# Moving stores and loads in SyncE's queue of a graph network's edge loop, and index gathers of 128 rows instead of 124

## The chip, the core and the metric

One core of one Trainium2 chip runs the whole program in one launch. The metric is device time of the launch in microseconds (us). A core has TensorE (PE) for matrix products, VectorE (DVE), ScalarE (ACT) and GpSimd (POOL), and SyncE (SP), which here only issues DMAs. Each engine has its own instruction stream and they meet in semaphores. Indirect gathers are issued by GpSimd, plain transfers by SyncE.

## The reference

A graph with N = 6250 nodes (F = 256 features, H = 4 heads of D = 64) and E = 200000 edges (src, dst), sorted by dst:

```python
h = relu(layernorm(x))
q, k, v = h @ Wq, h @ Wk, h @ Wv                      # (N, H, D)
e  = einsum('ehd,ehd->eh', k[src], q[dst]) / 16
a  = exp(e - segment_max(e, dst)[dst]);  a = a / segment_sum(a, dst)[dst]
rst = layernorm(segment_sum(v[src] * a, dst) + h) * g + b
x1 = x + layernorm(rst + ffn(rst)) * g + b            # ffn: 256 -> 1024 -> 256
h2 = relu(layernorm(x1));  xt = h2 @ weight           # (N, H, D)
al = softmax_heads(leaky_relu(al_l(xt)[src[:N]] + al_r(xt)[dst[:N]]))
x2 = x1 + sum over heads of al * xt[dst[:N]], repeated for each head
```

## The kernel before, in words

Nodes are tiled by R = 124 rows into NT = 51 tiles (windows). A group is G x P = 4 x 128 = 512 edges. A step s works on one group in one window, and there are 442 steps, taken as NP = 221 pairs (even and odd, h = 0 and 1). In an accumulator tile of 128 rows, rows 0 to 123 hold the sums of the window's nodes and rows 124 to 127 (R:P) the partial sums of the four parts of the step, which are stored to `part_tab` before the next step may overwrite them. Phases follow each other: schedule, feature (writes h_tab, kv_tab), edge, merge, node, output.

In the edge phase each engine runs a loop over pairs, six pairs per turn of a hardware loop. For pair i:

- SyncE loads for each step `meta` (indices), `nodes` (the edges' dst, broadcast to 128 partitions, four buffers) and `flags` (three buffers). For pair i-4 it waits for `acc_ready` and stores the four partial rows (line 599).
- GpSimd waits for `meta`, and for `pv_ready` six steps back (the slot in `kv` is free), and issues four gathers of 128 rows of 2 KB from kv_tab (line 617).
- VectorE: scan (656), equality of `nodes` with the window (628), scan (662), even accumulation of pair i-2 (691), shift (668), product with the gathered k (641) and its sum (645) for the even step, equality (634), product for the odd step (641), odd accumulation (698), equality (628), sum (645), equality (634).
- PE: line 749 brings q to the edges, 773 and 780 transpose, 757 sums the weighted v of a step; ScalarE: exponential (729) and the 32 products of v (711), which free a `kv` slot.

The even accumulation of pair i-2 waits for the odd store of the pair before, and the odd accumulation for the even store of its own pair:

```python
# accumulate_even                       # accumulate_odd
v.wait_ge(sums_ready, 2 * i - 3)        v.wait_ge(sums_ready, 2 * i - 2)
wait(v, part_out[1], 16 * (i - 2))      wait(v, part_out[0], 16 * (i - 1))
```

The node phase loops over tiles; SyncE loads h and x (lines 1105, 1111) and stores xt_tab and al_tab. Ahead of the loop it reads the indices of the first N edges, element by element, as [124, 51] tiles (lines 1114, 1115). GpSimd gathers 51 times 124 rows of 1040 bytes of xt_tab (line 1148) by dst; it may begin when the tiles that the indices need are stored. In the output phase GpSimd gathers 51 times 124 rows of 16 bytes from al_tab (line 1369), VectorE works on parts of seven tiles behind it (1385 to 1398), and SyncE stores them.

Of the kernel before, what the change touches and what calls it, by code (L numbers as in the profile page):

```python
# [5 lines left out]
i32 = mybir.dt.int32  # L6
i16 = mybir.dt.int16
ALU = mybir.AluOpType
# [3 lines left out]
P = 128  # L12
# [4 lines left out]
G = 4  # L17
# [40 lines left out]
def carve(arena, at, shape, dt=fp32):  # L58

    size = 1  # L60
    for n in shape[1:]:
        size *= n
    v = arena[0:shape[0], at:at + size]
    if dt is not fp32:
        v = v.bitcast(dt)
    if len(shape) == 3:
        v = v.rearrange("p (a b) -> p a b", b=shape[2])
    if len(shape) == 4:
        v = v.rearrange("p (a b c) -> p a b c", b=shape[2], c=shape[3])
# [429 lines left out]
def edge_phase(nc, T):  # L499
# [37 lines left out]
    with ExitStack() as ctx:  # L537
# [27 lines left out]
        def within(i, low, high):  # L565

            return not isinstance(i, int) or low <= i < high
# [6 lines left out]
        def windows(eng, i):  # L574

            even, odd = groups(eng, i)
            return tuple(eng.snap(w).with_bounds(min_val=0, max_val=NT) for w in (2 * i - even, 2 * i + 1 - odd))

        @block.sync
        def _(sp):  # L580
            def body(i, m, k):
                new, old = within(i, 0, NP), within(i, 4, NP + 4)
                if new:
                    ea = groups(sp, i)
                    for h in range(2):
                        s, u = 2 * i + h, 2 * m + h
                        wait(sp, local_ready, s - 2 * U + 1)
                        wait(sp, prod_ready, s - 2 * U + 1)
                        sp.sem_inc(load_begins, 1)
                        sp.dma_start(meta[:, u, :], T.meta_tab[:, bass.ds(ea[h] * (2 * G), 2 * G)]).then_inc(meta_in[u], 16)  # L590
                        wait(sp, hot_w_ready, s - NN + 1)
                        sp.dma_start(nodes[:, u % NN, :], T.dst_pad[bass.ds(ea[h] * EG, EG)].partition_broadcast(P)).then_inc(nodes_in[u % NN], 16)
                if old:
                    window = windows(sp, i - 4)
                for h in range(2):
                    if old:
                        s = 2 * (i - 4) + h
                        sp.wait_ge(acc_ready, s + 1)
                        sp.dma_start(T.part_tab[bass.ds(s * G, G), :], accF[R:P, bass.ds(window[h], 1), :].rearrange("p a f -> p (a f)")).then_inc(part_out[h], 16)
                    if new:  # L600
                        wait(sp, peak_ready, i - NF + 1)
                        sp.dma_start(flags[h * G * H:(h + 1) * G * H, m % NF, 0:P],
                                     T.flag_tab[bass.ds(ea[h] * G, G), :].unsqueeze(1).broadcast_to([G, H, P])).then_inc(flags_in[m % NF], 16)
            loop(sp, NP + 4, body)
            sp.wait_ge(part_out[0], 16 * NP)
            sp.wait_ge(part_out[1], 16 * NP)
# [399 lines left out]
def node_phase(nc, T):  # L1006
# [16 lines left out]
    attw = take([P, F])  # L1023
    gain, shift, b2 = take([R, F]), take([R, F]), take([R, F])
    b1, slope = take([P, KH]), take([P, KH])
    c.edge_src = take([R, NT], i32)
    c.edge_dst = take([R, NT], i32)
    last_dst, need = take([1, NT], i32), take([1, NT], i32)
    last_f = take([1, NT])
    rden = take([R, NT, H])  # L1030
# [11 lines left out]
    stA, stC, stD = take([R, 6]), take([R, 6]), take([R, 6])  # L1042
    mvA, mvC, mvD = take([R, 2]), take([R, 2]), take([R, 2])
    sdA, sdC, sdD, eps = take([R, 1]), take([R, 1]), take([R, 1]), take([R, 1])
    c.xg = take([R, NT, F + H])
    c.after = at
    assert at <= 52600, at
    ps = T.psum
# [9 lines left out]
    with ExitStack() as ctx:  # L1058
# [31 lines left out]

        @block.sync
        def _(sp):
            sp.dma_start(last_dst[0:1, 0:NT - 1], T.dst[0:(NT - 1) * R].rearrange("(t p) -> t p", p=R)[:, R - 1:R].rearrange("t p -> p t"),
                         allow_slow_non_contiguous=True).then_inc(last_in, 16)
            sp.dma_start(last_dst[0:1, NT - 1:NT], T.dst[N - 1:N].unsqueeze(0)).then_inc(last_in, 16)
            for tile, src in ((w1, T.W1.rearrange("(k p) n -> p k n", p=P)), (w2, T.W2.rearrange("(k p) n -> p k n", p=P)),
                              (wx[:, :, 0:F], T.weight.rearrange("(k p) n -> p k n", p=P)),
                              (att[:, 0, :], T.attn_r.rearrange("h d -> (h d)").partition_broadcast(P)),
                              (att[:, 1, :], T.attn_l.rearrange("h d -> (h d)").partition_broadcast(P)),
                              (gain, T.ln_g.partition_broadcast(R)), (shift, T.ln_b.partition_broadcast(R)), (b2, T.b2.partition_broadcast(R)),  # L1100
                              (b1, T.b1.rearrange("(k p) -> p k", p=P)), (slope, T.alpha.rearrange("(k p) -> p k", p=P))):
                sp.dma_start(tile, src, allow_slow_non_contiguous=True).then_inc(w_in, 16)

            def load_h(t, b):
                sp.dma_start(hin[:, b, :], T.h_tab[bass.ds(t * R, R), :]).then_inc(h_in[b], 16)

            def load_x(t, b):
                if isinstance(t, int) and t == NT - 1:
                    sp.dma_start(xin[0:TAIL, b, :], T.x[t * R:N, :]).then_inc(x_in[b], 16)
                else:  # L1110
                    sp.dma_start(xin[:, b, :], T.x[bass.ds(t * R, R), :]).then_inc(x_in[b], 16)
            load_h(0, 0)
            load_h(1, 1)
            sp.dma_start(c.edge_src, T.src[0:NT * R].rearrange("(t p) -> p t", p=R), allow_slow_non_contiguous=True).then_inc(idx_in, 16)
            sp.dma_start(c.edge_dst, T.dst[0:NT * R].rearrange("(t p) -> p t", p=R), allow_slow_non_contiguous=True).then_inc(idx_in, 16)
            sp.wait_ge(x_clear, 1)

            def body(j, b, turn):
                if window(j, -2):
                    sp.wait_ge(summed, j + 1)  # L1120
                    load_h(j + 2, b)
                if window(j, 2):
                    wait(sp, x2_ready, j - 3)
                    load_x(j - 2, b)
                if window(j, 4):
                    sp.wait_ge(xt_ready, j - 3)
                    store(j - 4, b)
# [12 lines left out]
        def _(pool):  # L1140

            pool.wait_ge(idx_in, 32)
            pool.wait_ge(need_ready, 1)
            for t in range(NT):
                tiles = pool.value_load(need[0:1, t:t + 1], min_val=1, max_val=NT)
                pool.wait_ge(xt_stored, tiles)
                pool.sem_inc(gather_begins, 1)
                pool.indirect_dma_start(out=c.xg[:, t, :], out_offset=None, in_=T.xt_tab[:, :],  # L1148
                                        in_offset=bass.IndirectOffsetOnAxis(ap=c.edge_dst[:, t:t + 1], axis=0)).then_inc(c.xg_in[t // PER_PART], 16)

        @block.vector
        def _(v):
# [18 lines left out]
                    link(nc.vector.tensor_reduce(wx[:, k, F + d * H:F + (d + 1) * H], attw.rearrange("p (h d) -> p h d", h=H), AX, ALU.add))  # L1171


            v.wait_ge(last_in, 32)
            link(nc.vector.tensor_copy(last_f, last_dst))
            link(nc.vector.tensor_scalar(last_f, last_f, 0.5, 1.0 / R, ALU.add, ALU.mult))
            link(nc.vector.tensor_scalar(last_f, last_f, 0.5, ROUND, ALU.add, ALU.add))
# [170 lines left out]
def output_phase(nc, T):  # L1348

    c = T.c  # L1350
    at = c.after
    al = carve(T.arena, at, [R, NT, H]); at += NT * H
    sc = carve(T.arena, at, [R, NT, H]); at += NT * H
    mx = carve(T.arena, at, [R, NT]); at += NT
    mixed = carve(T.arena, at, [R, NT, D]); at += NT * D
    assert at <= 52600, at
    xg = c.xg
    accF = c.acc[0:R].rearrange("p (t f) -> p t f", f=H * W)
    with ExitStack() as ctx:  # L1359
        def sem(name):  # L1360
# [12 lines left out]
        def _(v):  # L1373
            done = [0]

            def link(ins):
                done[0] += 1
                ins.then_inc(link_sem, 1)
                v.wait_ge(link_sem, done[0])
            for k in range(PARTS):  # L1380
# [1 line left out]
                s, m = sc[:, ts, :], mx[:, ts]  # L1382
                v.wait_ge(rows_in[k], 16 * (ts.stop - ts.start))
                v.wait_ge(c.xg_in[k], 16 * (ts.stop - ts.start))
                link(nc.vector.tensor_tensor(s, al[:, ts, :], xg[:, ts, F:F + H], ALU.add))  # L1385
                link(nc.vector.scalar_tensor_tensor(s, s, 0.01, s, ALU.mult, ALU.max))  # L1386
                link(nc.vector.tensor_reduce(m, s, AX, ALU.max))  # L1387
                nc.vector.tensor_tensor(s, s, bcast(m.unsqueeze(2), 2, H), ALU.subtract).then_inc(shifted, 1)  # L1388
# [51 lines left out]
```

## Time and profile before

| what | value |
|---|---|
| time, median of 3 runs | 3451.4 us (3447.14 to 3457.93) |
| the profiled execution | 3468.69 us, span 3466.9 us |
| PE / VectorE / ScalarE / GpSimd busy | 75% / 74% / 66% / 55% of the span |
| granted TensorE clock, mean | 0.918 |
| edge phase | about 225 to 2665 us |
| last store of the output | at the end of the span |

Busy shares are means over phases with different limits. The profile counts no instruction that only issues a DMA or waits as busy, so SyncE has no share; its issues are seen in the timeline as SPq. A wait is put down to what came last. Times inside the execution are counted from the start of its span.

### The profile page before, as it was taken

The page shows a single profiled execution, that of the slowest core. Times are in us where ns is not written, and L with a number is a line of the kernel's source. Part 1 is how long each engine was busy: PE and PEld are TensorE (multiplying, and loading weights), DVE is VectorE, ACT ScalarE, POOL GpSimd, SP SyncE. Part 2 cuts the span into 40 slices and gives each one's busy share as a digit, 9 for nine tenths or more (in the row PEclk, how much of TensorE's full clock was granted, in tenths as well). Part 3 has the DMA queues.
Part 4 walks back from the last instruction along what each step waited for, and adds up shares of the span by engine and source line. Part 5 has one row for each costly group of instructions (what it writes and reads, how often), then busy time and mean ns, then how long its engine had stood idle before and what let it go on. Part 6 is the DMA issues. An engine that isn't in the chain of part 4 may idle for free. (4 is left out here: it accounts for less than half of the span.)

```text
span 3466.9 us, 67578 instructions
## 1 busy us (share of the span) xinstructions
PE 2602.0 (75%) x11254; PEld 1972.5 (57%) x11255; DVE 2578.7 (74%) x4888; ACT 2274.4 (66%) x9423; POOL 1902.6 (55%) x1884
## 2 busy tenths in 40 slices
PE   2977777777777777777777777777777387899960
PEld 1545555555555555555555555555554266788850
DVE  7347777777777777777777777777786777788865
ACT  0337777777777777777777878777786005577740
POOL 1037767777767777767777777777673001500017
PEclk9999999999999999999999999999998558999985
DMA  6457777777777777777777777777775503511113
GB/s 154 136 164 225 228 214 218 224 217 219 218 215 218 215 216 224 216 217 222 218 220 216 220 219 229 222 214 215 206 224 126 76 26 52 104 45 44 45 27 76
DMA packets 381007, 605.35 MB, mean 175 GB/s; under 512 B 138710, under 2 KB 259412, under 8 KB 380776
## 3 DMA queue, kind: packets, MB, share of 16 engines
q0 software_dynamic: 150416, 470.42, 46.1%
q1 hardware_dynamic: 224139, 127.98, 14.9%
q10 hardware_dynamic: 6400, 6.40, 0.8%
q14 instruction: 37, 0.30, 0.0%
q8 instruction: 15, 0.25, 0.0%
HBM read 560.72 MB, written 43.72 MB: 174 GB/s over the span
## 5 line engine op out<-in xcount | busy, mean ns | idle before, releaser
L617 POOL DMA_INDIRECT arena<-kv_tab,arena x1768 | 1735.0, 981 | 692.0 <-issue 487.9
L711 ACT ACTIVATE arena<-arena 128x64 f32<-128x64 f32 x7072 | 1735.1, 333 | 7.2
L749 PE MATMUL psum<-arena 128*128 (+1 forms) x3536 | 968.5, 421 | 196.9 <-DVE arena L641 147.6
L749 PEld LDWEIGHTS psum<-arena 128*128 128x128 f32 x3536 | 689.1, 205 | 350.6 <-issue 250.4
L757 PE MATMUL psum<-arena 128*128 128x260 f32 x3536 | 848.0, 388 | 25.1 <-ACT arena L711 24.8
L757 PEld LDWEIGHTS psum<-arena 128*128 128x128 f32 x3536 | 657.0, 190 | 179.5 <-issue 69.1
L645 DVE TENSOR_REDUCE arena<-arena 128x16 f32<-128x1024 f32 x442 | 537.4, 1216 | 7.6
L641 DVE TENSOR_TENSOR arena<-arena,psum 128x1024 f32<-128x1024 f32 x442 | 533.6, 1207 | 11.4 <-DMA arena<-kv_tab,arena 11.4
L698 DVE SCALAR_TENSOR_TENSOR arena<-arena,psum 128x260 f32 x221 | 107.1, 485 | 531.8 <-DMA part_tab<-arena 431.8
L729 ACT ACTIVATE arena<-psum 128x32 f32<-128x32 f32 x221 | 50.3, 228 | 521.5 <-PE psum L780 521.4
L773 PE MATMUL psum<-arena 128*40 128x128 f32 x221 | 60.0, 271 | 334.7 <-DVE arena L645 334.5
L634 DVE TENSOR_TENSOR arena<-arena 128x512 f32<-128x512 f32 x442 | 301.4, 682 | 0.0
L1369 POOL DMA_INDIRECT arena<-al_tab,arena x51 | 77.1, 1511 | 366.5 <-PEq L1359 351.3
L773 PEld LDWEIGHTS psum<-arena 128*40 128x40 f32 x221 | 21.8, 99 | 416.5 <-issue 416.4
L1148 POOL DMA_INDIRECT arena<-xt_tab,arena x51 | 66.5, 1303 | 303.7 <-issue 303.4
L628 DVE TENSOR_SCALAR arena<-arena 128x512 f32<-128x512 int16 x442 | 217.9, 493 | 10.6 <-DMA arena<-dst_pad 10.4
L1317 PE MATMUL psum<-arena 128*128 128x124 f32 x1632 | 193.9, 278 | 6.4 <-ACT arena L1300 6.4
L1317 PEld LDWEIGHTS psum<-arena 128*128 128x128 f32 x1632 | 190.2, 194 | 13.6 <-ACT arena L1300 7.5
L1330 PE MATMUL psum<-arena 128*124 128x256 f32 x816 | 187.7, 384 | 0.0
L1277 ACT ACTIVATE arena<-psum,arena 128x124 f32<-128x124 f32 x408 | 155.7, 382 | 16.0 <-PE psum L1317 16.0
L1330 PEld LDWEIGHTS psum<-arena 128*124 128x124 f32 x816 | 150.7, 190 | 21.7
L1278 ACT ACTIVATE arena<-psum,arena 128x124 f32<-128x124 f32 x408 | 158.3, 388 | 0.0
(201 smaller groups left out, 2249.6 us busy)
## 6 DMA issues: line engine op xcount, KB each, us to landing
arena<-dst_pad SPq DMA_DIRECT2D x442, 128.0 KB
arena<-kv_tab,arena POOLq DMA_INDIRECT x1768
kv_tab<-arena SPq DMA_DIRECT2D x51, 224.0 KB
arena<-meta_tab SPq DMA_DIRECT2D x442, 4.0 KB, 2.9
arena<-flag_tab SPq DMA_DIRECT2D x442, 8.0 KB
part_tab<-arena SPq DMA_DIRECT2D x442, 4.1 KB
xt_tab<-arena SPq DMA_DIRECT2D x1, 6422.8 KB, 72.9
xt_tab<-arena SPq DMA_DIRECT2D x51, 125.9 KB
```

Source lines behind the costliest of these rows:

```text
L617: pool.indirect_dma_start(out=kv[:, u % U, g, :], out_offset=None, in_=T.kv_tab[:, :], in_offset=bass.IndirectOffsetOnAxis(ap=meta[:, u, g ...
L628: nc.vector.tensor_scalar(hot_w[:, h, :], nodes[:, u % NN, :], c.win_nodes[:, bass.ds(s, 1)], None, ALU.is_equal).then_inc(hot_w_ready, 1)
L634: nc.vector.tensor_tensor(hot_e[:, u % NE3, :, :], bcast(c.iota[:, 0:P].unsqueeze(1), 1, G), bcast(local.unsqueeze(2), 2, P), ALU.is_equal ...
L641: nc.vector.tensor_tensor(prod[:, :, :], kv[:, u % U, :, 0:F], qe[h], ALU.mult).then_inc(prod_ready, 1)
L645: nc.vector.tensor_reduce(score[:, b, h * G * H:(h + 1) * G * H], prod[:, :, :].rearrange("p g (h d) -> p (g h) d", h=H), AX, ALU.add).the ...
L711: o = nc.scalar.activation(pv[:, b, g, h, 0:D], kv[:, u % U, g, F + h * D:F + (h + 1) * D], ACT.Copy, scale=pv[:, b, g, h, D:W])
L749: o = nc.tensor.matmul(qe[h][:, g, :], hot_w[:, h, g * P:(g + 1) * P], qw, start=True, stop=True)
L757: o = nc.tensor.matmul(sums[h], hot_e[:, u % NE3, g, :], pv[:, b, g, :, :].rearrange("p h w -> p (h w)"), start=(g == 0), stop=(g == G - 1))
L1277: nc.scalar.activation(above[:, k, :], hid_ps[k], ACT.Relu, bias=b1[:, k:k + 1])
L1278: nc.scalar.activation(below[:, k, :], hid_ps[k], ACT.Relu, bias=b1n[:, k:k + 1], scale=-1.0).then_inc(halves, 1)
L1317: m = nc.tensor.matmul(hid_ps[n], w1[:, k, n * P:(n + 1) * P], rstT[:, k, :], start=(k == 0), stop=(k == KF - 1))
L1330: m = nc.tensor.matmul(ffn_ps, hid[:, b, n, :], w2[:, n, :], start=(n == 0), stop=(n == KH - 1))
```

## The change

Two parts. In the edge phase's SyncE loop the order within a turn becomes: even store of pair i-4; metadata of both steps of pair i and nodes of the even step; odd store of pair i-4; flags of both steps, nodes of the odd step. Before, metadata and nodes of both steps came first, then even store, flags, odd store, flags. No transfer is added or dropped, and no wait.

In the node and output phases the index tiles and the targets of the two gathers grow from 124 to 128 partitions, so each gather has 128 rows; the rows 124 to 127 hold the edges that the next tile has too, and are not used. The four extra index rows come by two more element-wise loads; the last dst of each tile comes by one load instead of two.

```diff
             def body(i, m, k):
                 new, old = within(i, 0, NP), within(i, 4, NP + 4)
+                if old:
+                    window = windows(sp, i - 4)
+                    store(0)
                 if new:
                     ea = groups(sp, i)
-                    for h in range(2):
-                        (wait local_ready, prod_ready) load meta[h]
-                        (wait hot_w_ready)             load nodes[h]
+                    load_meta(0)
+                    load_meta(1)
+                    load_nodes(0)
                 if old:
-                    window = windows(sp, i - 4)
-                for h in range(2):
-                    if old: (wait acc_ready) store[h]
-                    if new: (wait peak_ready) load flags[h]
+                    store(1)
+                if new:
+                    load_flags(0)
+                    load_flags(1)
+                    load_nodes(1)
...
-    c.edge_src = take([R, NT], i32)
-    c.edge_dst = take([R, NT], i32)
+    c.edge_src = take([P, NT], i32)
+    c.edge_dst = take([P, NT], i32)
...
-    c.xg = take([R, NT, F + H])
+    c.xg = take([P, NT, F + H])
...
-            sp.dma_start(last_dst[0:1, 0:NT - 1], T.dst[0:(NT - 1) * R]...)
-            sp.dma_start(last_dst[0:1, NT - 1:NT], T.dst[N - 1:N].unsqueeze(0))
+            sp.dma_start(last_dst, T.dst[P - R:P - R + NT * R]...)
...
-            sp.dma_start(c.edge_src, T.src[0:NT * R]...)
-            sp.dma_start(c.edge_dst, T.dst[0:NT * R]...)
+            for tile, lst in ((c.edge_src, T.src), (c.edge_dst, T.dst)):
+                sp.dma_start(tile[0:R, :], lst[0:NT * R]...)
+                sp.dma_start(tile[R:P, :], lst[R:(NT + 1) * R]...[0:P - R])
...
-            pool.wait_ge(idx_in, 32)
+            pool.wait_ge(idx_in, 64)
...
-    al = carve(T.arena, at, [R, NT, H]); at += NT * H
+    al = carve(T.arena, at, [P, NT, H]); at += NT * H
```

## Rows read from the trace of the kernel before

**Rows 1.** Windows: start:end, length; each engine's busy us (x); PEclk, DMA share, GB/s

```profile
300.00:350.00 50.00, 39.60 (x163) 29.80 (x162) 38.92 (x60) 39.48 (x171) 38.15 (x39) 0.97 0.78 228
1000.00:2000.00 1000.00, 773.30 (x3104) 575.78 (x3105) 769.31 (x1191) 781.95 (x3368) 714.48 (x730) 0.96 0.74 218
```

**Rows 2.** Waits, 1000 to 2000 us: who <- for whom: total us, times, longest

```profile
DVE arena L698 <- DMA part_tab<-arena: 202.7, 84, 3.8
...
POOL arena L617 <- ACT arena L711: 76.0, 81, 3.1
```

**Rows 3.** Waits of SyncE's queue, 1000 to 2000 us

```profile
SPq L599 <- DVE arena L698: 250.3, 91, 4.2
```

**Rows 4.** Timeline of one pair: start us, length us, instruction [idle before]

```profile
1503.96 0.48 DVE L698 SCALAR_TENSOR_TENSOR arena<-arena,psum 128x260 f32 x1 [2.02 <-DMA part_tab<-arena]
...
1504.89 0.29 SPq L599 DMA_DIRECT2D part_tab<-arena  x1
...
1505.38 0.72 SPq L602 DMA_DIRECT2D arena<-flag_tab  x1
...
1507.61 0.48 DVE L691 SCALAR_TENSOR_TENSOR arena<-arena,psum 128x260 f32 x1
1507.67 0.39 SPq L590 DMA_DIRECT2D arena<-meta_tab  x1
...
1508.32 0.38 SPq L592 DMA_DIRECT2D arena<-dst_pad  x1
...
1509.69 0.35 SPq L592 DMA_DIRECT2D arena<-dst_pad  x1
...
1511.24 0.35 SPq L599 DMA_DIRECT2D part_tab<-arena  x1
1511.44 3.76 PE L757 MATMUL psum<-arena 128*128 128x260 f32 x16
...
1514.93 0.49 DVE L698 SCALAR_TENSOR_TENSOR arena<-arena,psum 128x260 f32 x1 [2.53 <-DMA part_tab<-arena]
```

**Rows 5.** Timeline of VectorE's accumulations where the loads have ended

```profile
2632.09 0.48 DVE L691 SCALAR_TENSOR_TENSOR arena<-arena,psum 128x260 f32 x1
2638.27 0.48 DVE L698 SCALAR_TENSOR_TENSOR arena<-arena,psum 128x260 f32 x1 [1.39 <-PE psum L757]
2642.13 0.48 DVE L691 SCALAR_TENSOR_TENSOR arena<-arena,psum 128x260 f32 x1 [0.48 <-DMA part_tab<-arena]
```

**Rows 6.** Timeline at the start of the edge phase: a node load, its user

```profile
231.05 0.35 SPq L592 DMA_DIRECT2D arena<-dst_pad  x1
...
235.24 0.49 DVE L628 TENSOR_SCALAR arena<-arena 128x512 f32<-128x512 int16 x1 [4.85 <-DMA arena<-dst_pad]
```

**Rows 7.** Waits of GpSimd, 350 to 1000 us, then 2000 to 2640 us

```profile
POOL arena L617 <- ACT arena L711: 47.1, 52, 2.9
...
POOL arena L617 <- ACT arena L711: 43.2, 42, 3.1
```

**Rows 8.** Timeline: two gathers from kv_tab and an equality beside the first

```profile
1506.01 1.38 POOL L617 DMA_INDIRECT arena<-kv_tab,arena  x1 [0.30 <-issue]
...
1506.82 0.45 DVE L628 TENSOR_SCALAR arena<-arena 128x512 f32<-128x512 int16 x1
...
1507.69 0.95 POOL L617 DMA_INDIRECT arena<-kv_tab,arena  x1 [0.30 <-issue]
```

**Rows 9.** Timeline of GpSimd, output phase: two of 51 gathers

```profile
3362.42 1.28 POOL L1369 DMA_INDIRECT arena<-al_tab,arena  x1 [0.31 <-issue]
...
3375.09 3.00 POOL L1369 DMA_INDIRECT arena<-al_tab,arena  x1 [0.30 <-issue]
```

**Rows 10.** Line 1148: count, ns min/median/max, first and last start

```profile
L1148 POOL DMA_INDIRECT arena<-xt_tab,arena x51: 1281/1283/1512, 2927.9 to 3008.3; - x51
```

**Rows 11.** Waits, 2927 to 3012 us

```profile
DVE arena L1263 <- DMA arena<-in_x: 13.2, 2, 9.3
```

**Rows 12.** Waits, 2840 to 2960 us

```profile
DVE arena L1206 <- DMA arena<-h_tab: 6.6, 1, 6.6
```

More of the change, by code:

```diff
@@ L582, in body, with store, load_meta @@
                 new, old = within(i, 0, NP), within(i, 4, NP + 4)
+                def store(h):
+                    s = 2 * (i - 4) + h
+                    sp.wait_ge(acc_ready, s + 1)
+                    sp.dma_start(T.part_tab[bass.ds(s * G, G), :], accF[R:P, bass.ds(window[h], 1), :].rearrange("p a f -> p (a f)")).then_inc(part_out[h], 16)
+                def load_meta(h):
+                    s, u = 2 * i + h, 2 * m + h
+                    wait(sp, local_ready, s - 2 * U + 1)
+                    wait(sp, prod_ready, s - 2 * U + 1)
+                    sp.sem_inc(load_begins, 1)
+                    sp.dma_start(meta[:, u, :], T.meta_tab[:, bass.ds(ea[h] * (2 * G), 2 * G)]).then_inc(meta_in[u], 16)
@@ new lines, in load_nodes, with load_flags @@
+                def load_nodes(h):
+                    s, u = 2 * i + h, 2 * m + h
+                    wait(sp, hot_w_ready, s - NN + 1)
+                    sp.dma_start(nodes[:, u % NN, :], T.dst_pad[bass.ds(ea[h] * EG, EG)].partition_broadcast(P)).then_inc(nodes_in[u % NN], 16)
+                def load_flags(h):
+                    wait(sp, peak_ready, i - NF + 1)
+                    sp.dma_start(flags[h * G * H:(h + 1) * G * H, m % NF, 0:P],
+                                 T.flag_tab[bass.ds(ea[h] * G, G), :].unsqueeze(1).broadcast_to([G, H, P])).then_inc(flags_in[m % NF], 16)
@@ L583, in body @@
+                if old:
+                    window = windows(sp, i - 4)
+                    store(0)
                 if new:
                     ea = groups(sp, i)
-                    for h in range(2):
[L586 to L592, printed above, removed]
@@ L593, in body @@
-                if old:
-                    window = windows(sp, i - 4)
-                for h in range(2):
[L596 to L603, printed above, removed]
+                    load_meta(0)
@@ L1092, in _ @@
         def _(sp):
-            sp.dma_start(last_dst[0:1, 0:NT - 1], T.dst[0:(NT - 1) * R].rearrange("(t p) -> t p", p=R)[:, R - 1:R].rearrange("t p -> p t"),
+            sp.dma_start(last_dst, T.dst[P - R:P - R + NT * R].rearrange("(t p) -> t p", p=R)[:, R - 1:R].rearrange("t p -> p t"),
                          allow_slow_non_contiguous=True).then_inc(last_in, 16)
-            sp.dma_start(last_dst[0:1, NT - 1:NT], T.dst[N - 1:N].unsqueeze(0)).then_inc(last_in, 16)
             for tile, src in ((w1, T.W1.rearrange("(k p) n -> p k n", p=P)), (w2, T.W2.rearrange("(k p) n -> p k n", p=P)),
@@ L1113, in _ @@
             load_h(1, 1)
-            sp.dma_start(c.edge_src, T.src[0:NT * R].rearrange("(t p) -> p t", p=R), allow_slow_non_contiguous=True).then_inc(idx_in, 16)
-            sp.dma_start(c.edge_dst, T.dst[0:NT * R].rearrange("(t p) -> p t", p=R), allow_slow_non_contiguous=True).then_inc(idx_in, 16)
+            for tile, lst in ((c.edge_src, T.src), (c.edge_dst, T.dst)):
+                sp.dma_start(tile[0:R, :], lst[0:NT * R].rearrange("(t p) -> p t", p=R), allow_slow_non_contiguous=True).then_inc(idx_in, 16)
+                sp.dma_start(tile[R:P, :], lst[R:(NT + 1) * R].rearrange("(t p) -> p t", p=R)[0:P - R], allow_slow_non_contiguous=True).then_inc(idx_in, 16)
             sp.wait_ge(x_clear, 1)
@@ L1171, in _ @@
                     link(nc.vector.tensor_reduce(wx[:, k, F + d * H:F + (d + 1) * H], attw.rearrange("p (h d) -> p h d", h=H), AX, ALU.add))
-            v.wait_ge(last_in, 32)
+            v.wait_ge(last_in, 16)
             link(nc.vector.tensor_copy(last_f, last_dst))
@@ L1356, in output_phase @@
     assert at <= 52600, at
-    xg = c.xg
+    xg = c.xg[0:R]
     accF = c.acc[0:R].rearrange("p (t f) -> p t f", f=H * W)
@@ L1384, in _ @@
                 v.wait_ge(c.xg_in[k], 16 * (ts.stop - ts.start))
-                link(nc.vector.tensor_tensor(s, al[:, ts, :], xg[:, ts, F:F + H], ALU.add))
+                link(nc.vector.tensor_tensor(s, al[0:R, ts, :], xg[:, ts, F:F + H], ALU.add))
                 link(nc.vector.scalar_tensor_tensor(s, s, 0.01, s, ALU.mult, ALU.max))
```

## The prediction

> **What bounds the kernel now.** I read the stretches first. The edge phase runs from about 225 to 2665 us, two thirds of the span, and is uniform: between 1000 and 2000 us no engine is full (VectorE 77%, GpSimd 71%), and 730 gathers at eight to a pair of steps are 91.25 pairs, so one pair takes 10.96 us [rows 1]. A loop in which nobody is full is bound by a chain of waits. In the waits of the same stretch the reader should look at two rows: VectorE idles 202.7 us in front of the odd accumulation (line 698) until a part store has landed, and GpSimd idles 76.0 us for a kv slot that ScalarE has not freed [rows 2]. The second is a follower: the gathers could go faster, but their consumers are late. The queue of SyncE waits only for line 698, 250.3 us in that stretch, that is 2.7 us in each pair, and never for the even accumulation (line 691), so SyncE comes late to the even store and early to the odd one [rows 3].
>
> The timeline of one pair shows the ring. The even accumulation starts at 1507.61 and ends at 1508.09, but SyncE is then issuing metadata and node loads, and the even store goes out only at 1511.24. It is seen as landed at 1514.93, 3.7 us later, where line 698 starts; it had idled 2.53 us, since 1512.40. A lap earlier the end of line 698 (1504.44) is followed 0.45 us later by the odd store (1504.89), then flags, the next pair's loads, the even store, and so on round [rows 4]. So the ring is SyncE's order plus the landing of the even store, and the change cuts it.
>
> **The even store, directly behind its accumulation.** In the new order SyncE meets the even store before the loads. From the odd accumulation's end I add what it has to issue, with spacings of [rows 4]: store after 0.45, flags after another 0.49, second flags about 0.9 later, its end 0.73, the second node load 0.3 later and 0.4 long, the register loads for the windows 1.20 (end of the second node load, 1510.04, to 1511.24). That is about 4.5 us. The even accumulation ends 3.65 us after the odd one (1504.44 to 1508.09); with the 0.45 of a semaphore, SyncE could have issued at 4.1. It is late by some 0.4 us instead of 2.7. The store starts at about 0.85 us behind the accumulation's end and lands by 3.7 us more, at 4.6. What is late next is the partial sum: the odd product sum on PE (line 757, first 8 of the 16 matmuls that start at 1511.44 and take 3.76 us) ends near 1513.3, 5.2 us behind the even accumulation's end. So the store has 0.6 us to spare and line 698 waits for PE.
>
> What that gives can be read off a place where the loads are over already: in the drain, line 698 at 2638.27 waits 1.39 us for PE instead of 2.2 to 2.5 for a store, and even accumulations stand 10.04 us apart (2632.09 to 2642.13) [rows 5]. The loop of VectorE and PE alone is therefore about 10.0 us, with a floor of 1.4 us idle; the 84 store waits average 2.4 us [rows 2]. The granted clock is 0.96 there [rows 1], and the pairs with low clock are longer; estimate 10.0 to 10.3 with them.
>
> **The odd store.** It is issued 0.45 us behind line 698, as before, but behind two metadata loads and one node load. Those end, at 0.35 + 1.57 (group registers, 1506.10 to 1507.67) + 0.65 + 0.65 + 0.4 = 3.6 us behind the start of the even store, before line 698 ends, so SyncE stands waiting for it as now. The next even accumulation needs its landing: 3.65 to 3.9 us behind line 698's end, against 0.45 + about 2.7 to 3.2. In the drain this wait shows once as 0.48 us [rows 5]. It costs nothing if the period is 10.4; if it shows in each pair it costs up to 0.5.
>
> **Loads moved.** Metadata of pair i now goes out some 2.4 us behind an even accumulation instead of 0.4 us ahead of its end (1507.67 against 1508.09) [rows 4]. If GpSimd is the bound, the gathers of that pair take 10.4 us and must have landed for the products two laps further on, so they begin at about 2 x 10.4 + 3 - 4 - 10.4 = 9 us behind the same accumulation; the metadata, even with the 3.7 us of a store's landing, are there at 6. Price nothing; bound, if GpSimd ran ahead as far as now, 0.3 us a pair. The first node load goes out near 3.7 us behind the even accumulation; a node load issued at 231.05 was usable at 235.24, 4.2 us [rows 6]; it is due at the next pair's first equality, about 9 us behind. The second one has a whole lap. Both nothing; without that cover each microsecond of lateness would stand in every pair. SyncE's work per pair does not change (10.96 less 2.7 of waiting is 8.2 us), so its queue fits in 10 us.
>
> **What is late next.** GpSimd. Its pace without being blocked can be measured twice: 39 gathers in 50 us from 300 to 350 us, when slots were free, is 1.28 us each or 10.26 a pair [rows 1]; and the long stretches without the waits for ScalarE, where each of these rows holds also the 0.30 us that every gather takes to issue: 76.0 less 81 x 0.30 = 51.7; 47.1 less 52 x 0.30 = 31.5; 43.2 less 42 x 0.30 = 30.6 [rows 2, 7]. 948.3 us for 91.25 pairs is 10.39 a pair. That is above 10.0 to 10.3, so GpSimd becomes the bound, and what is to be had is the sum of these waits: 51.7 + 31.5 + 30.6 = 114 us. The DMA engines carried 228 GB/s at a share of 0.78 in the unblocked stretch [rows 1] and need about 230: no bound.
>
> **Sharper look at that pace.** The gather at 1506.01 took 1.38 us instead of 0.95, and the equality of VectorE (line 628) ran from 1506.82 to 1507.27 in it [rows 8]. The mean is 0.979 (714.48 over 730) [rows 1]; by the clean 0.95 that is 0.03 x 8 = 0.23 us a pair now. I keep the measured pace. [...]
>
> **Gathers of 128 rows.** The closing phase is GpSimd's: 51 gathers from al_tab, 124 rows of 16 bytes, 1.28 us each and 0.30 between, with stretched ones (3.00) beside VectorE's work [rows 9]. The xt gathers, 124 rows of 1040 bytes, have the same 1.28 (median) [rows 10]. Size does not matter, so what sets 1.28 against the 0.95 of the kv gathers [rows 8] is probably the shape, 124 against 128 rows. Nearest row: 0.95. Gain 0.33 x 51 = 17 us, all on the path, since seven gathers still take longer (7 x 1.25 plus stretches of 2.4) than VectorE's part of some 8 us. Other end: four more rows at 1.28/124 each, 2 us lost. The xt gathers lie beside the node loop and end long before it; denser, they could lengthen the stall for in_x (13.2 us now) [rows 11]: taken as nothing, bounds -10 to +10. At the start of the node phase SyncE issues two element-wise index loads more and one less; h_tab's load behind them already costs 6.6 us of VectorE [rows 12]. The additions are 408 elements beside 12648: +2, bounds 0 to +8.
>
> **Sum.** -114 - 17 + 2 = -129 us. The profiled execution (3468.7 us, span 3466.9) becomes 3340; it lay 17 above the median of the runs, so for a median of 3451.4 I say 3322.
>
> **Rivals.** (1) GpSimd bounds at about 10.4 a pair, forecast: 3300 to 3345 (index gathers without gain: 3341). Chance 0.63. (2) The wait goes only half: the odd store in front of line 691, or PE at low clock, keeps the pair at 10.65. For it: the 0.48 in the drain [rows 5]; against it: the 0.6 us to spare, and that line 698 now waits for a store, not for PE, in 84 of 91 pairs [rows 2]. (10.96 - 10.65) x 221 = 69, with the tail 84: 3367. Chance 0.20. [...] Chance 0.07, of which 0.02 has no gain. (4) Slower: the even store now leaves right behind the flags and the second node load and lands late. The ring is then 4.5 + landing + 0.5 us; with 3.7 it is 8.7, and it passes 10.96 only from a landing of 6.0 us up. At 7 us a pair takes 12.0: +230, near 3665. Nothing near 6 shows. Chance 0.04. (5) Loads are so late behind a waiting SyncE that nothing is won: within 10 us. Chance 0.03. The remaining 0.03 is quicker than forecast: GpSimd at a clean 10.0 a pair would give 3322 - 0.39 x 221 = 3236, but the PE and VectorE loop stops it near 3290.
>
> **Numbers.** A measurement here tells about 0.3%, 10 us, from no change. Faster 0.91 (cases 1, 2, the gaining part of 3, and the quicker one), same 0.03, slower 0.06. The range takes (1), (2) and half of (3): 3285 to 3385.
>
> **What would show it.** Right: line 698 waits for PE at 1.0 to 1.5 us, almost never for part_tab; GpSimd waits for ScalarE nearly nothing; VectorE begins to wait for kv_tab at line 641; a pair is 10.4; SyncE waits for both lines 691 and 698; al gathers at 0.95. Wrong: waits of line 691 for part_tab above 0.3 us a pair (rival 2), a gather mean above 1.0 us (3), line 698 behind part_tab with landings above 5 us (4), waits for meta_tab or dst_pad (5).

## The result, and the profile after

The changed kernel takes 3358.1 us (median, 3352.1 to 3365.9) against 3454.7 (3447.1 to 3461.6): ratio 0.972, 95% interval 0.969 to 0.975. Forecast was 3322, range 3285 to 3385. The same kernel measured again later, on a chip where the kernel before took 3469.3, gave 3337.4, ratio 0.961 (0.958 to 0.964); what made the two differ is told below.

The profiled execution has a span of 3360.2 us against 3466.9. Cut at the first kv gather, the end of the last odd accumulation, the first load of the node phase and the first al gather, it reads:

| stage, us | before | after | difference | forecast |
|---|---|---|---|---|
| edge | 2435.5 | 2310.0 | -125.5 | -114 |
| merge | 188.3 | 188.5 | +0.2 | 0 |
| node | 509.4 | 538.0 | +28.6 | +2, and 0 (-10 to +10) for the xt gathers |
| output | 106.1 | 95.6 | -10.5 | -17 |

The spans differ by 106.7 us where 129 were forecast. The edge phase gave 11.5 us more than its term, the output phase 6.5 less, and the node phase lost 26.6 more than its term.

First the edge phase of the changed kernel, in one window (columns as in [rows 1]):

```profile
1000.00:2000.00 1000.00, 774.92 (x3278) 585.25 (x3277) 820.41 (x1253) 827.49 (x3563) 765.01 (x771) 1.00 0.78 230
```

771 gathers are 96.4 pairs, 10.38 us each (forecast 10.39, before 10.96). The waits in that stretch answer to [rows 2] (line 658 is the old 641, 715 the old 698, 708 the old 691, 634 the old 617):

```profile
DVE arena L658 <- DMA arena<-kv_tab,arena: 165.6, 96, 2.5
...
DVE arena L708 <- DMA part_tab<-arena: 5.5, 13, 0.7
...
POOL arena L634 <- ACT arena L728: 4.9, 16, 0.3
```

The 202.7 us in front of the odd accumulation are gone. VectorE now idles in front of the product of the odd step, until the gather has landed, 1.7 us a pair. GpSimd waits for nobody: about 0.30 us stands in front of every gather, and over the whole edge phase the longest of these gaps is 0.32 us (3.14 before). In the kernel before, the gaps added up to 676.8 us, now to 538.6. SyncE's queue, against [rows 3]:

```profile
SPq L587 <- DVE arena L715: 221.5, 96, 3.1
SPq L587 <- DVE arena L708: 0.2, 1, 0.2
```

and one pair in the timeline, against [rows 4]:

```profile
1509.02 0.45 DVE L708 SCALAR_TENSOR_TENSOR arena<-arena,psum 128x260 f32 x1
...
1510.22 0.34 SPq L587 DMA_DIRECT2D part_tab<-arena  x1
...
1511.86 1.10 SPq L594 DMA_DIRECT2D arena<-meta_tab  x2
...
1514.53 1.22 DVE L658 TENSOR_TENSOR arena<-arena,psum 128x1024 f32<-128x1024 f32 x1 [1.88 <-DMA arena<-kv_tab,arena]
...
1515.67 0.48 DVE L715 SCALAR_TENSOR_TENSOR arena<-arena,psum 128x260 f32 x1
```

The even store starts 0.75 us behind its accumulation's end (1509.47 to 1510.22) instead of 3.15, and long before line 715 wants it. The granted clock in the edge phase went from 0.96 to 1.00. PE's longest idle in front of line 790 (the old 773) fell from 3.1 to 2.0 us beside it; no run tested whether the one made the other, and order only, below, has 1.1 us there at a clock of 0.99.

Then the node phase, waits from 2800 to 2900 us, against [rows 11]:

```profile
DVE arena L1281 <- DMA arena<-in_x: 41.3, 2, 33.3
...
ACT arena L1323 <- DMA al_tab<-arena: 17.6, 1, 17.6
```

Within the time of the 51 xt gathers of 128 rows (2804.9 to 2869.8) the node loop comes to a stop: VectorE stands 33.3 us in one wait for x. SyncE's own queue shows it too; one store issue takes 14.61 us instead of 0.3:

```profile
2826.89 17.13 SPq L1128 DMA_DIRECT2D arena<-in_x  x1
2844.23 14.61 SPq L1152 DMA_DIRECT2D xt_tab<-arena  x1
2859.03 8.96 SPq L1153 DMA_DIRECT2D al_tab<-arena  x1
```

In the output phase a clean gather is down from 1.28 to 0.95 us, as forecast ([rows 9]). Of the 51, 12 are stretched where 18 were before, but they are stretched further: together 16.6 us over the clean time instead of 12.1. Three lines of that phase:

```profile
3277.11 1.97 POOL L1387 DMA_INDIRECT arena<-al_tab,arena  x1 [0.30 <-issue]
...
3280.09 2.03 DVE L1416 TENSOR_TENSOR arena<-arena 124x1792 f32<-124x1792 f32 x1
...
3280.64 2.30 POOL L1387 DMA_INDIRECT arena<-al_tab,arena  x1 [0.30 <-issue]
```

### The profile page after: what moved, and what is told of

Same layout as the page of the kernel before. It is cut to its first block and busy times, and to the rows that moved or that the text cites. A ratio compares the mean times of both kernels' runs of the same rounds, so it can differ in the third digit from the quotient of the medians.

```text
span 3360.2 us, 67579 instructions
## 1 busy us (share of the span) xinstructions
PE 2510.8 (75%) x11254; PEld 1923.7 (57%) x11255; DVE 2601.0 (77%) x4888; ACT 2275.1 (68%) x9423; POOL 1888.3 (56%) x1884
## 5 line engine op out<-in xcount | busy, mean ns | idle before, releaser
L766 PE MATMUL psum<-arena 128*128 (+1 forms) x3536 | 888.5, 395 | 248.0 <-DVE arena L658 197.4
L766 PEld LDWEIGHTS psum<-arena 128*128 128x128 f32 x3536 | 641.5, 191 | 386.0 <-issue 304.3
L774 PE MATMUL psum<-arena 128*128 128x260 f32 x3536 | 831.6, 386 | 7.7 <-ACT arena L728 7.6
L774 PEld LDWEIGHTS psum<-arena 128*128 128x128 f32 x3536 | 656.2, 190 | 145.6 <-issue 26.6
L1387 POOL DMA_INDIRECT arena<-al_tab,arena x51 | 64.5, 1265 | 410.0 <-PEq L1377 394.8
L645 DVE TENSOR_SCALAR arena<-arena 128x512 f32<-128x512 int16 x442 | 232.2, 525 | 12.1 <-DMA arena<-dst_pad 11.7
L1166 POOL DMA_INDIRECT arena<-xt_tab,arena x51 | 49.7, 975 | 303.3 <-SPq L1149 288.1
L1335 PEld LDWEIGHTS psum<-arena 128*128 128x128 f32 x1632 | 191.5, 196 | 13.4 <-ACT arena L1318 7.2
L1348 PE MATMUL psum<-arena 128*124 128x256 f32 x816 | 188.3, 384 | 0.0
L1276 DVE SCALAR_TENSOR_TENSOR arena<-arena 128x124 f32<-128x124 f32 x408 | 129.0, 345 | 37.2 <-ACT arena L1296 35.2
```

The lines of the kernel that those rows point to most:

```text
L645: nc.vector.tensor_scalar(hot_w[:, h, :], nodes[:, u % NN, :], c.win_nodes[:, bass.ds(s, 1)], None, ALU.is_equal).then_inc(hot_w_ready, 1)
L766: o = nc.tensor.matmul(qe[h][:, g, :], hot_w[:, h, g * P:(g + 1) * P], qw, start=True, stop=True)
L774: o = nc.tensor.matmul(sums[h], hot_e[:, u % NE3, g, :], pv[:, b, g, :, :].rearrange("p h w -> p (h w)"), start=(g == 0), stop=(g == G - 1))
L1335: m = nc.tensor.matmul(hid_ps[n], w1[:, k, n * P:(n + 1) * P], rstT[:, k, :], start=(k == 0), stop=(k == KF - 1))
L1348: m = nc.tensor.matmul(ffn_ps, hid[:, b, n, :], w2[:, n, :], start=(n == 0), stop=(n == KH - 1))
```

## The experiments

Twelve runs. All stages are measured as above, from each one's profiled execution; the gather means are those of the kv gathers from 1000 to 2000 us.

| kernel | time (ratio to before, 95%) | edge | gather mean, ns | node | output |
|---|---|---|---|---|---|
| order only | 3319.7 (0.961, 0.958 to 0.964) | 2278.8 | 966 | 507.9 | 106.2 |
| rows only | 3486.4 (1.008, 1.005 to 1.010) | 2432.6 | 986 | 538.2 | 95.5 |
| xt 124 | 3317.3 (0.959, 0.956 to 0.962) | 2298.9 | 976 | 509.2 | 95.5 |
| paced | 3313.0 (0.959, 0.955 to 0.962) | 2292.8 | 971 | 497.1 | 95.5 |
| spread | 3311.9 (0.956, 0.954 to 0.959) | 2297.1 | 973 | 496.5 | 95.5 |
| slow rows | 3357.3 (0.970, 0.966 to 0.973) | 2309.9 | 993 | 542.8 | 95.6 |
| three | 3233.6 (0.934, 0.932 to 0.936) | 2182.4 | 969 | 537.3 | 95.6 |
| other form | 3341.3 (0.965, 0.963 to 0.966) | 2291.4 | 977 | 539.3 | 95.5 |
| late store | 3341.3 (0.962, 0.958 to 0.966) | 2289.6 | 976 | 536.9 | 95.5 |
| slower rows | 3327.6 (0.958, 0.954 to 0.962) | 2292.9 | 982 | 522.8 | 95.8 |
| after again | 3337.4 (0.961, 0.958 to 0.964) | 2289.7 | 979 | 538.9 | 95.7 |
| paced again | 3300.8 (0.951, 0.948 to 0.954) | 2288.4 | 981 | 496.8 | 95.6 |

The first four were measured together, then the next four, then the last four; each set of four shares its runs of the kernel before (medians 3463.2, 3465.6 and 3469.3). Spread gathers other rows of xt_tab than the reference wants, and three leaves out a quarter of the edges' rows.

**Each part alone.** The first takes SyncE's new body into the kernel before, the second puts the old body back into the changed kernel.

```diff
             def body(i, m, k):
                 new, old = within(i, 0, NP), within(i, 4, NP + 4)
-                ...   # loads of both steps, even store, flags, odd store, flags
+                ...   # even store, loads, odd store, flags, loads   (order only; rows only is the reverse)
```

> The kernel before with the new order of SyncE's queue alone; all gathers of the node and output phases keep 124 rows. Theory A (the order cuts the ring of SyncE and the even store, and GpSimd's gathers bound the edge phase at 10.38 us a pair; the rows of 128 lose in the node phase what they win in the output phase): edge phase 125 us shorter, node and output phases as before, time 3454.7 - 125 = 3330. Rival B (the node phase of the changed kernel is slower because the edge phase ends earlier or leaves something behind, not by the rows): node phase 28 us longer here too, 3358. In both the edge phase is at 10.4 us a pair, with the odd accumulation no longer waiting for part_tab.

> The changed kernel with the old order of SyncE's queue; the gathers of the node and output phases have 128 rows. Theory A: edge phase as before (10.96 us a pair), node phase 28 us longer, output phase 10 us shorter, time 3454.7 + 18 = 3473. Rival B (rows are harmless, the node phase was disturbed by the order): 3454.7 - 10 = 3444.

Order only: node and output phases are those of before within 1.5 us, so B is out. Its edge phase is 157 us shorter than the one before and 31 shorter than the changed kernel's with the same SyncE code, which A had not expected. Rows only: +28.8, -10.6, and an edge phase as before. The rows of 128 as they stand are a loss of 18 us by the stages and of 23 us by the medians (3486.4 against 3463.2).

**Which of the rows.** The xt gathers back at 124 rows:

```diff
-                pool.indirect_dma_start(out=c.xg[:, t, :], ... ap=c.edge_dst[:, t:t + 1] ...
+                pool.indirect_dma_start(out=c.xg[0:R, t, :], ... ap=c.edge_dst[0:R, t:t + 1] ...
```

> The changed kernel, but the 51 gathers from xt_tab have 124 rows again; those from al_tab keep 128, and so do the index loads. Theory A (what costs the node phase is the xt gathers of 128 rows alone): the stall for x loads shrinks from 41 to about 13 us and the store wait of 18 us goes, time 3358 - 27 = 3331. Rival C (the extra index loads disturb the loop's first loads and that sets off the stall): 3358 within 5.

The node phase is 509.2 us. Theory A holds. The extra index loads (rival C) cost about 2 us at the start of the phase: the first store of xt_tab comes 68.6 us behind the phase's first load (68.3 in the changed kernel) instead of 66.3.

**Pace, or each gather.**

```diff
                 pool.wait_ge(xt_stored, tiles)
+                pool.wait_ge(xt_stored, 4 * t // 5 + 1)
```

> The changed kernel, but the xt gather of tile t waits until 4t/5 + 1 tiles are stored, so the 51 gathers of 128 rows are spread over most of the node loop instead of standing back to back. Theory D (the stall comes from the gathers' rate: they all read the rows of the first few nodes faster than the DMA engines can deliver them, and the node loop's own loads queue up behind): the stall goes altogether, also the 15 us that the kernel before lost, time 3358 - 41 = 3317. Rival E (each gather of 128 rows disturbs the loop by itself, whenever it comes): the loss is spread and stays, 3358 within 8.

497.1 us: the stall goes altogether, with the 12 us that the kernel before lost by it. Rival E falls.

**Why they block.** The edges are sorted by dst and the first 2505 belong to node 0, so the first 20 gathers read one row 128 times each. The index tile is replaced by the partition number, and the gathers begin when two tiles are stored:

```diff
+            link(nc.vector.tensor_copy(c.spread[:, :], bcast(c.part[:, 0:1], 1, NT)))
...
+                pool.wait_ge(xt_stored, 2)
...
-                                        in_offset=bass.IndirectOffsetOnAxis(ap=c.edge_dst[:, t:t + 1], axis=0))
+                                        in_offset=bass.IndirectOffsetOnAxis(ap=c.spread[:, t:t + 1], axis=0))
```

> The changed kernel, but the 51 xt gathers of 128 rows use the row numbers 0 to 127 instead of the edges' dst, so the 128 rows of a gather are all different (its output phase therefore mixes other rows than the reference's; no work is left out). Their number, size and pace stay. Theory D1 (the stall comes from 128 reads of the same row, node 0, 1, ... of a list sorted by dst): node loop without the stall, node phase about 497 us as in the paced run, time 3358 - 41 = 3317. Rival D2 (any 51 gathers of 128 rows in 64 us stop the node loop): node phase 538 us, time 3358.

496.5 us at nearly the same pace: the 51 starts take 65.9 us (2800.4 to 2866.3) against 64.0. D1 holds and D2 falls. Windows of the changed kernel in its stall, then of this one (the last two columns are DMA share and GB/s):

```profile
2815.00:2825.00 10.00, 9.76 (x65) 8.62 (x64) 9.08 (x33) 7.27 (x27) 7.66 (x8) 1.00 1.02 85
2825.00:2835.00 10.00, 7.56 (x52) 6.74 (x50) 1.64 (x5) 2.71 (x10) 7.56 (x9) 1.00 0.96 90
```

```profile
2815.00:2825.00 10.00, 10.00 (x70) 8.98 (x69) 9.24 (x34) 6.84 (x25) 7.58 (x8) 1.00 0.62 150
2825.00:2835.00 10.00, 9.76 (x70) 8.85 (x69) 8.99 (x35) 6.97 (x26) 7.85 (x8) 1.00 0.61 143
```

With one row read over and over the DMA engines are busy at 0.96 to 1.02 with 85 to 90 GB/s; with different rows they carry 143 to 150 at 0.61 to 0.62. The trace's packets say where the time goes: a gather of 128 rows is 32 packets of 4160 bytes, four rows each, and such a packet takes 0.57 us (median) in the changed kernel and 0.18 us in this one. So the share near 1 in the stall stands for packets that take long, and not for many bytes.

**Pace or shape.** Two fillers of GpSimd between the xt gathers:

```diff
+                nc.gpsimd.memset(T.arena[:, TOP - 112 * (t + 1):TOP - 112 * t], 0.0)                      # slow rows
...
+                nc.gpsimd.memset(T.arena[:, TOP - 300:TOP], 0.0).then_inc(filled, 1)                       # slower rows
+                pool.wait_ge(filled, t + 1)
                 pool.indirect_dma_start(out=c.xg[:, t, :], ...
```

> The changed kernel with a small memset of GpSimd (128 x 112) between the xt gathers, so that the gathers of 128 rows come at about the pace that those of 124 rows had (1.59 us each). Theory P (pace decides: 1.25 against 1.59 us): node phase near the 509 us of the gathers of 124 rows, time about 3330. Rival S (the shape decides: 128 rows lie on the queues in another way than 124): node phase 538 us, time 3358. In between if both count.

> The changed kernel with a longer memset of GpSimd (128 x 300) ahead of each xt gather of 128 rows and a wait for its end, so that they come every 1.6 to 1.8 us, as slowly as those of 124 rows did or slower. Theory P (pace decides): node phase 500 to 512 us, time about 3328. Rival S (the shape decides: 128 rows reach the queues in another way than 124 do): node phase 530 us or more, time 3350 to 3360.

The first filler slowed the gathers only to one in 1.36 us (67.8 us for 50 intervals), too little to tell: inconclusive at 542.8. The second brought 1.63 us, a little slower than the 1.61 of 124 rows, and the node phase was 522.8: between both bounds, so neither theory alone. Pace gives back about 16 of 29 us; some 14 remain at equal pace. What makes that part was not isolated: the filler itself may be in it, since with the first one the node phase was 4 to 5 us longer than without.

The two shapes do lie differently on the DMA engines, and the packets of GpSimd's queue show it. A 16-byte al gather of 128 rows is 16 packets of 128 bytes, that is 16 shares of eight rows. One of 124 rows is 4 packets of 496 bytes, four shares of 31 rows, and 12 more packets of 124 bytes that carry no row. The xt gathers divide in the same way, and at equal pace a packet of four rows takes 0.62 us (median) in the gathers of 128 rows and 0.30 in those of 124. What sets the number of shares, no run shows; 124 and 128 rows are the only two shapes here.

**What bounds the edge phase.** A gather fewer in each step, with the fourth quarter of each slot set to zero once:

```diff
-                    for g in range(G):
+                    for g in range(G - 1):
...
-                v.wait_ge(kv_in[u % U], 64 * (turn6 + 1))
+                v.wait_ge(kv_in[u % U], 48 * (turn6 + 1))
...
+            nc.vector.memset(kv[:, :, G - 1, :], 0.0).then_inc(edge_set, 1)
```

> The changed kernel with three of the four kv gathers of each step; the fourth quarter of the slot is set to zero once and read as such, so a quarter of the edges counts as zero. Everything else in the edge phase runs as before. Theory G (GpSimd's issue is the bound of the edge phase now, and behind it stands the loop of VectorE and PE at 10.0 to 10.1 us): 10.1 us a pair, edge phase 221 x 0.27 = 60 us shorter than the changed kernel's 2310, time 3298. Rival F (something else holds 10.38, the SyncE lap or PE): edge phase within 10 us of 2310. If the loop were much shorter than I think, GpSimd at three quarters would allow 7.8 us a pair.

G holds in kind: 613 gathers in 1000 us, six a pair, are 9.79 us, 0.3 below my floor of 10.1. This run takes away a quarter of the gathers' traffic too (191 GB/s instead of 230), so alone it does not tell issue from traffic; what does is that GpSimd's gathers stand back to back in the changed kernel. The wait that is left is PE's, 1.37 us a pair, as in the drain of [rows 5]:

```profile
DVE arena L715 <- PE psum L775: 139.3, 102, 1.4
```

**Stretched gathers.** Runs with the same edge code differ by 31 us in that phase (2278.8 to 2310.0). GpSimd's own time explains it: in all of them no gap in front of a gather is above 0.32 us, and the edge phase less the time inside the 1768 gathers is 558 to 561 us. So GpSimd bounds every one of them, and a pair takes eight times the mean gather and 0.305 us: 10.17 us at 966 ns (order only), 10.38 at 992 (changed kernel). What is left to explain is the mean. VectorE's equality of nodes and window got another form:

```diff
-                nc.vector.tensor_scalar(hot_w[:, h, :], nodes[:, u % NN, :], c.win_nodes[:, bass.ds(s, 1)], None, ALU.is_equal)
+                nc.vector.tensor_tensor(hot_w[:, h, :], nodes[:, u % NN, :], bcast(c.win_nodes[:, bass.ds(s, 1)], 1, EG), ALU.is_equal)
```

> The changed kernel with VectorE's equality of nodes and window (two a pair) as a tensor-tensor form with the window's number repeated, instead of the tensor-scalar form. [...] Rival M (the stretched gathers come from the DMA queues' load): gather mean stays at 0.99, pair 10.38, time 3358; or slower, if the longer equality falls into VectorE's chain, by up to 221 x 0.4 = 88 us.

If the tensor-scalar form made the stretch, the mean would have come back to 0.95 us and the time to 3303. It did not: the mean is 977 ns, inside the spread of the kernels with the old form, and the time 3341.3; gathers are stretched beside the new form too (which takes 0.68 us, mean from 1000 to 2000 us, where the old one takes 0.53):

```profile
1509.94 0.68 DVE L651 TENSOR_TENSOR arena<-arena 128x512 f32<-128x512 f32 x1
...
1510.32 1.12 POOL L634 DMA_INDIRECT arena<-kv_tab,arena  x1 [0.30 <-issue]
...
1510.90 0.65 DVE L645 TENSOR_TENSOR arena<-arena 128x512 f32<-128x512 int16 x1
```

M predicted 10.38 a pair; it is 10.24 (781 gathers). Two loops meet there: GpSimd has only two longer gaps in the whole phase, 1.9 us together, and VectorE waits for PE 134.2 us in 1000 (line 715 for line 774), its floor of 1.37 us a pair.

The operation to look at is the other equality, line 651 (634 in the kernel before), which compares two tiles in SBUF. It ends at 1510.62 above, and the gather ends 0.82 us later, at 1511.44. In [rows 8] it is the same, with this line in front:

```profile
1505.89 0.68 DVE L634 TENSOR_TENSOR arena<-arena 128x512 f32<-128x512 f32 x1
```

It ends at 1506.57 and the gather of 1.38 us at 1507.39, again 0.82 us later; the equality that the prediction blamed (line 628) starts only at 1506.82. Counted over all fourteen traces, for the VectorE operation that covers a kv gather from 0.125 to 0.25 us behind its start:

| VectorE operation | gathers | stretched above 1.00 us |
|---|---|---|
| line 651, both inputs in SBUF | 2245 | 2081 |
| second scan (line 679), both inputs in SBUF | 400 | 385 |
| line 645 in its old form, tensor-scalar | 691 | 195 |
| first scan (line 673), one input in PSUM | 737 | 107 |
| product (line 658), one input in PSUM | 5533 | 12 |
| sum (line 662), one input | 5804 | 26 |

Under the old form of line 645 gathers are stretched too, 195 of 691, but few start under it. Line 651 is the one that costs. What it adds, counted as the time above 0.946 us of the stretched gathers in which it was the last to end, is 68.8 us in the changed kernel's profile, 48.1 in its second one and 37.1 in order only. Without it the edge phases of all eleven runs with the new order and eight gathers a pair are 2238 to 2244 us, so this one line makes nearly the whole spread. In the output phase it is the product of 1792 elements (line 1416 above, and 1412): 12 gathers of 12 that start under one end 0.82 us behind it, and in the kernel before 12 of 12 end 1.15 us behind it. All this is read from traces; no run moved line 651 or took an input of it out of SBUF. Nor does a trace show what keeps a gather going until 0.82 us behind that operation's end.

**A dose of lateness.** Both metadata loads go ahead of the even store again:

```diff
-                if old:
-                    window = windows(sp, i - 4)
-                    store(0)
                 if new:
                     ea = groups(sp, i)
                     load_meta(0)
                     load_meta(1)
+                if old:
+                    window = windows(sp, i - 4)
+                    store(0)
+                if new:
                     load_nodes(0)
```

> The changed kernel, but SyncE loads the metadata of both steps before the even store instead of behind it. Theory A's ring, with numbers: from the odd accumulation's end to the even store's start 7.2 us (4.55 in the changed kernel, 6.8 in the kernel before), plus a landing of 3.2 to 3.7, plus 0.5 for the odd accumulation: 10.9 to 11.4 us a pair, the odd accumulation waiting for part_tab again; edge phase 2410 to 2520, time 3358 + 100 to 3358 + 210, middle 3510. Rival N (the order matters little, what counts is that the odd store and flags are apart from the loads): 10.4 us a pair, 3358.

My number fails: it is 10.24 us a pair (781 gathers) and 3341.3 us, as the changed kernel beside it, which is what rival N said of the outcome. GpSimd has no gap above 0.32 us here either. VectorE's wait for the store is back, though, in front of line 716:

```profile
DVE arena L716 <- DMA part_tab<-arena: 128.4, 80, 2.1
```

Measured over all such pairs from 1000 to 2000 us:

| | before | late store | after |
|---|---|---|---|
| end of odd accumulation to start of even store | 6.79 | 6.87 | 4.66 |
| start of even store to odd accumulation, where it waited | 3.64 | 2.89 | never waited |
| with 0.48 for the accumulation itself | 10.91 | 10.24 | |
| period | 10.94 | 10.25 | 10.38 |

The three legs make up the whole lap, so their sum must meet the period; what tells is the legs. The even store is issued as late as before, but it is seen as landed 0.75 us sooner. By the records of its semaphore it lands 3.38 us behind its start in the kernel before, 2.57 with the late store and 2.84 in the changed kernel (medians). In the kernel before, the last 128 KB node load starts 1.5 us ahead of it, behind another one; with the late store 4.0 us ahead, with two metadata loads between; in the changed kernel 1.8 us ahead, but alone. That the node loads make the difference is likely, and no run moved them alone. With the shorter landing the ring stands at 10.24 us, GpSimd's own pace in this run (eight times 0.976 and 0.305 us).

**The same again.**

> The changed kernel once more, unchanged, to see how much the edge phase of one and the same code varies: it was 2310 us here, and 2279 to 2299 in runs with the same edge code. If the stretched gathers come from where VectorE's work happens to lie against them, another execution gives another length: 2275 to 2315, with mean gather and edge phase moving together. If each kernel is fixed: 2310 within 3, gather 0.992.

> The changed kernel with xt gathers spread over the node loop, once more, beside the changed kernel in the same call. Theory D: node phase 497 us against 538, output phase the same 95.5 us, time 41 us below the changed kernel's. Rival: the 46 us between them in separate calls were mostly the edge phase's luck, and less than 30 us are left side by side.

The changed kernel's edge phase is 2289.7 here with a gather mean of 979, so it is not fixed by the code. Both of its profiles have the same sum without the stretch of line 651 (2241.2 and 2241.6). Side by side, pacing gives 36.5 us (3337.4 to 3300.8), 44 in the profiled spans; the node phases are 538.9 and 496.8. The paced kernel, 0.951 of the kernel before, beats the changed one too.

## Why the prediction was right, and where it was not

- **The ring of SyncE and the even store bounds the edge phase.** Right: with the new order VectorE's wait for the store went from 202.7 us to none in 1000, and GpSimd's gaps from 676.8 to 538.6 us.
- **The even store goes early and its wait ends.** Right: 0.83 us behind the accumulation on average, and not one wait of line 715 for part_tab in 1000 us. The landing was carried over at 3.7 us; it measured 2.84 (median).
- **Next is GpSimd, 10.39 us a pair.** Right: in every run with the new order and eight gathers a pair its gathers stand back to back, but for two gaps in the run other form. The pace itself is not fixed; it was 10.38 in the changed kernel's first profile and 10.16 in order only, by how many gathers start under line 651. The floor of VectorE and PE is 9.8, not 10.0 to 10.3, and the granted clock there was 1.00 and not 0.96. The term of -114 measured -125 to -157: GpSimd's gaps gave 138 us, the ramp at the end 2 to 3, and the gathers' own time took 15 back in the changed kernel and gave 16 more in order only.
- **The gather stretched by line 628.** The reading was wrong: line 634 stretched it. Rival 3, of which the range takes half, was built on line 628; no run shows its term, a loss by that line's form, for with another form the gather mean stayed at 977 ns. What the runs showed in its place: the stretch by line 634 (651 now) grew from 49.3 to 68.8 us in the phase, 0.09 us a pair, and a gather mean above 1.0 us did not come.
- **The odd store costs nothing.** Right within 0.06 us a pair (5.5 us).
- **Loads moved.** Right: no wait of more than the issue time for meta_tab, next to none for dst_pad.
- **Index loads +2.** Right (66.3 to 68.3).
- **Signs that did not come.** Line 715 (the old 698) was to wait for PE by 1.0 to 1.5 us. In the changed kernel's profile it has no such row, since the gather wait ends last; in order only it waits 1.2 us. And SyncE was to wait for both accumulations; it waits 0.2 us for the even one in 1000 us.
- **al gathers, -17.** The step from 1.28 to 0.95 us is right, its value was mis-sized: -10.5. The clean part gave 17.1 us, the stretch beside VectorE's products took 4.5 back (mean 1511 to 1265 ns, 12.5 us over 51), and the work behind the last gather 2.
- **xt gathers beside the node loop, 0 within 10.** This is the term that failed, +26.6. I had seen the 13.2 us stall and called the gathers hidden. Hidden work was not harmless: it fills the DMA engines with reads of one row (share 0.96 to 1.02 at 85 to 90 GB/s; spread and paced take the stall away), and the loop's x loads come late meanwhile (41.3 us in two waits of VectorE).
- **Why 124 rows cost 1.28 us and 128 rows 0.95.** The shape, as the prediction guessed. The packets give a likely reason: 16 shares of 31 entries against 16 of eight, where the 31 in the twelve shares without a row are an estimate of mine, from their 124 bytes as 31 times 4. No run tried a third shape.

The sum came near partly by luck: of the 33 us that the node and output terms missed, the edge term's own error gave 11.5 back. It is -129 forecast and -97 measured, and in the set where the edge phase ran shorter -132, which meets the forecast only because the larger gain of the order covers the loss of the node phase.

## What to carry to other kernels

A store that others wait for should be issued when its data are ready, and what stands just ahead of it in its queue is worth a look; add up the ring (issue order, landing, consumer) and compare it with the period before changing anything. Before making a background gather faster, look at what it reads and whom it shares the DMA engines with: here spreading it over the loop was worth more than making each one 0.33 us shorter. And where GpSimd's gathers bound a loop, look at which VectorE operation runs when each one starts, and at its end: here one line with both inputs in SBUF made 37 to 69 us, more than many an edit.

## What the runs showed of the hardware

- 51 gathers whose 128 rows of 1040 bytes are mostly the same row filled the DMA engines (share 0.96 to 1.02) at 85 to 90 GB/s, and a wait for another load took 33 us; with 128 different rows the share was 0.62 at 150 GB/s. A packet of four rows took 0.57 us against 0.18 (medians).
- A gather of 128 rows takes GpSimd 0.95 us (rows of 16, 1040 and 2048 bytes; medians of the changed kernel, and 1.16 for the xt gathers of paced) and one of 124 rows 1.28 us (16 and 1040 bytes). With rows of 16 bytes the first goes out in 16 packets of eight rows (128 bytes), the second in four packets of 31 rows (496 bytes) and twelve without a row (124 bytes).
- A gather that started while VectorE ran an operation with both inputs in SBUF was stretched in 2081 of 2245 cases (line 651 and the old 634) and ended 0.82 us behind that operation (median, 128 rows); beside a product with one input in PSUM 12 of 5533 were stretched.
- A 4 KB store landed in 3.38 us (median) close behind two 128 KB loads and in 2.57 with the last such load 4.0 us ahead.
